# Table lookup stage of a two-layer kernel: repeating the indices with TensorE instead of over memory

## Chip, cores and metric

The kernel runs on the 8 cores of one Trainium2 chip as one launch. The metric is the device time in microseconds of the slowest core. Three runs of the kernel before: median 382.79 us (380.59 to 383.33).

## The reference, cut to what matters

Input x is 4 x 1024 tokens of 256 features. Layer 0: xn = layernorm(x); x + attention0(xn) + ffn0(xn). Layer 1: the same pattern with 16-head softmax attention and a routed mixture of 8 experts. The change lies in layer 0 alone:

```python
def _ghost_linear(x, idx, lut):        # lut has 16 entries
    w = lut[idx]
    return jnp.einsum('bsh,oh->bso', x, w)
gate = _ghost_linear(x, gate_idx, lut)     # gate_idx, up_idx: 688 x 256
up = _ghost_linear(x, up_idx, lut)
h = jax.nn.silu(gate) * up
return _ghost_linear(h, down_idx, lut)     # down_idx: 256 x 688
# attention0: query, keys, values = lin(h, Wq), lin(h, Wk), lin(h, Wv);
# qw = exp(lin(query, Wqa) * scale), divided by its cumsum; pooled_query = cumsum(qw * query); ...
```

## The kernel before

Two cores share a batch; each works on all 1024 tokens in two blocks of 512. All of layer 0 is done in pairs of float32r values (a high part, copied by ScalarE, and a low part, the rest, by VectorE), with three matmuls for each product (`split3`, lines 53 to 55).

*The lookup stage* turns 128 x 4288 indices into float weights without a gather. The indices are cut into nine slices of 432 to 512 columns (`LOOKUPS`). Of each slice, every row is needed on four neighbouring partitions, where partition 4r+e holds table entry e of a quad. For each of the four quads of the 16-entry table VectorE makes a 0/1 mask (line 726: index == entry, 4 x 464 columns of bf16), and TensorE multiplies it with a small table, 12 matmuls of 32 columns of weights (line 433, `look_up`), adding up in one of four banks. Four masks may be ahead (`MASKS`, semaphores `mask_ok`, `mask_used`). `keep` (ScalarE, line 591) and `keep_low` (VectorE, line 732) take a finished slice out of PSUM.

*How the indices come.* `load_raw` loads int32 indices, `convert` (ScalarE, line 585) makes bf16 of them, `store_rows` (line 320) writes them to memory and `load_indices` (line 328) reads every row four times into `region`. The nine slices go in five chunks: one slice, then four times two. All DMAs are issued by SP's queue, in order, so each wait in it holds up what stands behind.

*Around it.* Every engine's queue is an order written out by hand. Between the masks VectorE does the statistics of the layernorm, the low parts of the turned tokens (`turned_low`), of the weights (`weight_low`), of the queries (`split_low`); ScalarE the square roots, `normalise`, `turned_high`, `weight_high`, `query`, `split_high`, `exponential`; TensorE the transposes (`turn`), `bias_of_norm`, and the projections of Q and its second weights QA, at the places given by `TURNS`, `QUERIES` and `SECONDS` as (slice, quad). GpSimd makes `ident`, `eye`, and the routing masks for layer 1 (lines 134 to 147). After the last `keep_low` VectorE does the running sums (`sum_up`), then the first `reciprocal` (line 787); TensorE goes on with `gate_and_up(0)`. Raw weights lie in `stage`; `load_ahead` loads weights of layer 1 into `region` and the tile `qkv` (`spare_sb`) once the last mask is made.

Of the kernel before, what the change touches and what calls it, by code (L numbers as in the profile page):

```python
# [79 lines left out]
def build(nc, a, out):  # L80
    with ExitStack() as whole:
# [40 lines left out]
        idx_rows = [nc.dram_tensor(f"idx_rows{c}", [QUARTER, 4 * n], BF16) for c, n in enumerate(CHUNK_COLS)]  # L122
# [48 lines left out]
CHUNKS = [(0,), (1, 2), (3, 4), (5, 6), (7, 8)]  # L171
# [23 lines left out]
def run_layer0(nc, a, idx_rows, spare_sb, scope, sem, x_sb, order, ident, mean, var, rstd, shift, stat_raw, eps_col, routing, region,  # L195
# [7 lines left out]
    def indices(c):  # L203
# [55 lines left out]
    def acc(j):  # L259
# [38 lines left out]
    TURNS = {(0, 3): [(0, 0), (0, 1), (0, 2), (0, 3)], (2, 1): [(1, 0)], (2, 2): [(1, 1)], (2, 3): [(1, 2), (1, 3)]}  # L298
    QUERIES = {(2, 3): [0, 1, 2, 3]}
    SECONDS = {(3, 1): [0], (3, 3): [1], (4, 3): [2, 3]}  # L300

    @block.sync
    def _(sp):
# [5 lines left out]
        def load_raw(c):  # L309
            halves = [slice(h * HALF_P, (h + 1) * HALF_P) for h in range(2)]  # L310
            for i in CHUNKS[c]:
                lo, n = LOOKUPS[i]
                at = column_in_chunk(i)
                for h in range(2):
                    sp.dma_start(raw_idx[c][halves[h], at:at + n], a["idx"][0:HALF_P, h, lo:lo + n]
                                 ).then_inc(raw_idx_in[c % 2], 16)

        def store_rows(c):
            sp.wait_ge(converted, c + 1)
            sp.dma_start(idx_rows[c].ap().rearrange("r (j f) -> j r f", j=4), row_idx[c]).then_inc(row_idx_out[c % 2], 16)  # L320

        def load_indices(c):

            sp.wait_ge(*rows_stored(c))
            if c >= 2:
                sp.wait_ge(*indices_arrived(c - 2))
            copies = idx_rows[c].ap().rearrange("r (e f) -> r e f", e=1).broadcast_to([QUARTER, 4, 4 * CHUNK_COLS[c]])
            sp.dma_start(indices(c).rearrange("p j f -> p (j f)"), copies).then_inc(idx_in[c % 2], 16)
# [1652 lines left out]
```

## Time and profile before

| | |
|---|---|
| median of 3 runs | 382.79 us |
| profiled execution, its time | 381.68 us |
| its span, slowest core (5) | 379.7 us |
| spans of the 8 cores | 376.2 to 379.7 us |
| granted TensorE clock, core 5 | 0.946 |
| busy in the span: PE, DVE, ACT, POOL | 83%, 67%, 50%, 33% |

The span goes from the first to the last instruction of a core; the time of the execution holds 2.0 us more. PE is TensorE, DVE VectorE, ACT ScalarE, POOL GpSimd; PEld is TensorE's loading of weights; SPq is SyncE's queue, which issues DMAs. A granted clock of 1.00 is 2.4 GHz, 0.50 is 1.2 GHz. The lookup stage lasts from the start to about 80 us, the rest of layer 0 to about 167 us, and layer 1 to the end.

### The profile page before, as it was taken

The numbers are of one execution on the slowest core, as the hardware profiler recorded it, in microseconds if no ns is written. First come the engines' busy times: TensorE is split into PE (matmuls) and PEld (weight loads), VectorE is DVE, ScalarE is ACT, GpSimd is POOL, SyncE is SP. The second block draws the span as 40 slices with busy tenths as digits, with TensorE's granted clock in tenths as the row PEclk, the third lists the DMA queues.
The fourth block names the chain that finished last, engine by engine and source line by source line (L and its number), as shares of the span: only waits on it lengthen the run. The fifth ranks groups of instructions, "written<-read, shape, count | busy, mean of one in ns | idle before, by whom it ended". The sixth has DMA issues, their size and how long they took to land.

```text
span 379.7 us, 5454 instructions; the slowest of 8 cores (376.2 to 379.7 us)
## 1 busy us (share of the span) xinstructions
PE 317.0 (83%) x1979; PEld 199.3 (52%) x1979; DVE 252.9 (67%) x400; ACT 188.1 (50%) x335; POOL 126.5 (33%) x128
## 2 busy tenths in 40 slices
PE   0078969796998997958994989989899999998975
PEld 0043735464776786856973867777523323322224
DVE  3567735889979599373579576777698888850004
ACT  2295742331344511437574424424477777787671
POOL 8400000038626453406975658646301001010000
PEclk9998988899699898996989899999999999999999
DMA  4976281059000000007059992000000000000001
GB/s 87 254 195 185 52 237 58 2 148 293 24 0 0 2 1 3 0 9 210 0 180 195 176 183 45 0 2 0 1 2 1 3 0 4 0 1 3 0 0 57
DMA packets 21608, 24.79 MB, mean 65 GB/s; under 512 B 3774, under 2 KB 18766, under 8 KB 21582
## 3 DMA queue, kind: packets, MB, share of 16 engines
q1 hardware_dynamic: 21582, 24.44, 26.5%
q8 instruction: 16, 0.26, 0.3%
q14 instruction: 10, 0.08, 0.1%
HBM read 20.41 MB, written 3.98 MB: 64 GB/s over the span
## 4 chain that ended last, share of the span: by engine, by line
PE 37%; DVE 7%; ACT 4%; POOL 4%; issue 2%; DMA 1%; ACTq 0%; DVEq 0%; POOLq 0%
PE ps L1432 8%; PE ps L1414 7%; PE ps L1422 5%; PE ps L1344 2%; PE ps L53 2%; PE ps L54 2%; PE ps L55 2%; POOL k_stack L1272 2%; PE ps L1389 2%; PE ps L1393 2%; PE ps L1391 2%; ACT parts L1608 2%; ACT parts L1624 1%; DVE half_max L1727 1%; DVE equal L1764 1%
## 5 line engine op out<-in xcount | busy, mean ns | idle before, releaser
L1608 ACT ACTIVATE parts<-ps 128x512 f32<-128x512 f32 x128 | 65.8, 600 | 23.2 <-PE ps L1414 23.2
L1817 DVE TENSOR_REDUCE half_max<-ps 128x1 f32<-128x512 f32 x90 | 56.0, 682 | 8.2 <-PE ps L1422 8.0
L433 PE MATMUL ps<-mask,table 128*32 128x464 bf16 (+2 forms) x432 | 30.7, 441 | 26.4 <-DVE mask L726 26.3
L1414 PE MATMUL ps<-q_stack,k_stack 99*128 99x512 bf16 x128 | 45.3, 382 | 4.6 <-ACT parts L1608 3.2
L388 POOL TENSOR_TENSOR stage<-stage 128x512 f32<-128x512 f32 x8 | 14.7, 1856 | 72.1 <-DVE stage L776 72.1
L433 PEld LDWEIGHTS ps<-mask,table 128*32 128x32 bf16 x432 | 11.9, 111 | 42.3 <-issue 24.8
L1432 PE MATMUL ps<-parts,v_sb 128*32 128x512 f32 x256 | 34.1, 605 | 0.1
L1727 DVE TENSOR_REDUCE half_max<-ps 128x1 f32<-128x512 f32 x38 | 26.1, 687 | 12.1 <-PE ps L1344 12.1
L1422 PE MATMUL ps<-k_stack,q_stack 96*128 96x512 bf16 x90 | 33.7, 380 | 0.4 <-DVE half_max L1817 0.4
L1414 PEld LDWEIGHTS ps<-q_stack,k_stack 99*128 99x128 bf16 x128 | 11.7, 97 | 39.2 <-ACT parts L1608 24.7
L53 PE MATMUL ps<-xt_hi,gu_hi 128*128 128x512 f32 (+2 forms) x56 | 27.8, 496 | 2.7 <-DVE qkv L1748 2.7
L787 DVE RECIPROCAL stage<-stage 128x512 f32<-128x512 f32 x8 | 26.7, 3342 | 0.0
L726 DVE TENSOR_SCALAR mask<-region,entry 128x1856 bf16<-128x1856 bf16 (+2 forms) x36 | 23.7, 710 | 4.3 <-PE ps L433 2.5
L53 PE MATMUL ps<-xt_hi,f_hi 128*116 128x512 f32 (+1 forms) x48 | 20.3, 424 | 4.5 <-DVE hid L768 4.5
L381 POOL TENSOR_TENSOR hid_lo<-hid,hid_hi 116x512 fp32r<-116x512 f32 (+1 forms) x12 | 16.3, 1361 | 21.4 <-ACT hid_hi L652 21.4
L54 PE MATMUL ps<-xt_hi,gu_lo 128*128 128x512 f32 (+2 forms) x56 | 22.1, 395 | 0.0
L1254 POOL TENSOR_TENSOR m_parts<-neg_max,zeros 128x16 bf16<-128x16 f32 x4 | 0.9, 220 | 63.6 <-DVE neg_max L1813 63.6
L55 PE MATMUL ps<-xt_lo,gu_hi 128*128 128x512 f32 (+2 forms) x56 | 22.0, 393 | 0.0
L1235 POOL TENSOR_TENSOR hid_parts<-qkv,hid_parts 128x512 fp32r<-128x512 f32 (+1 forms) x13 | 17.2, 1321 | 13.3 <-ACT hid_parts L1601 13.3
L1824 DVE RECIPROCAL inv<-ps 128x16 f32<-128x16 f32 x4 | 1.0, 258 | 30.9 <-PE ps L1441 30.9
L54 PE MATMUL ps<-xt_hi,f_lo 128*116 128x512 f32 (+1 forms) x48 | 20.0, 417 | 0.0
L55 PE MATMUL ps<-xt_lo,f_hi 128*116 128x512 f32 (+1 forms) x48 | 19.8, 414 | 0.0
(239 smaller groups left out, 775.3 us busy)
## 6 DMA issues: line engine op xcount, KB each, us to landing
k_stack<-k_parts SPq DMA_DIRECT2D x24, 128.0 KB, 5.0
region<-idx_rows SPq DMA_DIRECT2D x2, 976.0 KB, 8.4
k_parts<-parts SPq DMA_DIRECT2D x4, 384.0 KB, 2.6
q_stack<-q_parts SPq DMA_DIRECT2D x24, 64.0 KB, 5.0
region<-in_gate_w SPq DMA_DIRECT2D x2, 704.0 KB, 8.9
region<-in_up_w SPq DMA_DIRECT2D x2, 704.0 KB, 7.1
dn<-in_down_w SPq DMA_DIRECT2D x1, 1408.0 KB, 9.4
x_sb<-in_x SPq DMA_DIRECT2D x2, 512.0 KB, 6.2
```

The source lines that it names most:

```text
L53: pe.matmul(out, w_hi, x_hi, start=first, stop=False, skip_group_check=True)
L54: pe.matmul(out, w_lo, x_hi, start=False, stop=False, skip_group_check=True)
L55: return pe.matmul(out, w_hi, x_lo, start=False, stop=last, skip_group_check=True)
L433: ins = pe.matmul(ps[j * QUARTER:(j + 1) * QUARTER, i % LOOK_BANKS, 0:cols], table[:, r, quad, :], mask[:, n % MASKS, j, 0:cols], start=(q ...
L726: dve.tensor_scalar(mask[:, m % MASKS, :, 0:n], indices(c)[:, :, lo:lo + n], entry[:, quad:quad + 1], None, ALU.is_equal).then_inc(mask_ok, 1)
L787: dve.reciprocal(sums[:, u, :], sums[:, u, :]).then_inc(recip_ok, 1)
L1414: pe.matmul(ps[:, n % 3, :], k_stack[hg][0:ROWS + PART, j, s * P:(s + 1) * P], q_stack[hg][0:ROWS + PART, j, :], start=True, stop=True).th ...
L1422: pe.matmul(ps[:, max_bank(g, u), :], q_stack[g][0:ROWS, j, qt * P:(qt + 1) * P], k_stack[g][0:ROWS, j, kh * BLK:(kh + 1) * BLK], start=Tr ...
L1432: ins = pe.matmul(o_ps[32 * j:32 * j + VW, :], v_sb[:, s, h, :], probs[:, s % 2, j, :], start=(s == 0), stop=(s == KT - 1))
L1608: act.activation(probs[:, s % 2, j, :], ps[:, (HG * t + j) % 3, :], ACT.Exp, scale=1.0 / HD ** 0.5).then_inc(exp_ok, 1)
L1727: dve.tensor_reduce(half_max[:, u // HU, u % HU:u % HU + 1], misc, AX.X, ALU.max, negate=True).then_inc(first_reduced, 1)
L1817: dve.tensor_reduce(half_max[:, g % 2, u:u + 1], ps[:, max_bank(g, u), :], AX.X, ALU.max, negate=True).then_inc(reduced, 1)
```

## The change

The indices of slices 0 to 3 no longer go over memory. GpSimd makes a 0/1 matrix `pick` of 128 x 512; a matmul of its quarter j with the converted rows gives every row of that quarter four times (`spread`: four matmuls a slice, into banks 4 to 7), and ScalarE or VectorE copies the result as bf16 to where the masks read it (`take_spread`: two banks a copy; VectorE has the second half of slice 0 and both halves of slice 3). Slices 4 to 8, in three chunks, still go over memory. The raw weights K, KA and V move from `stage` to `spare_sb`, and are loaded once the four spreads are done. `weight_high` no longer waits for the bias matmuls, and ScalarE does a small Sqrt first. The orders of all queues are new: the statistics come after the first masks; transposes, queries and second queries stand one to two slices later; the split of the second block of queries and the exponentials come after the weights K, KA, V; `sum_up(0, 0)` stands between the last masks and the first half of `gate_and_up(0)` within the last slice. The diff, cut to its core (adapted are also the semaphore counts, the places in `stage` of the raw indices and the wait for `root`):

```diff
-CHUNKS = [(0,), (1, 2), (3, 4), (5, 6), (7, 8)]
+CHUNKS = [(0,), (1,), (2,), (3,), (4,), (5, 6), (7, 8)]
+BY_PE = 4
+BY_DVE = ((0, 1), (3, 0), (3, 1))
...
+    pick = stage[:, 3 * KD * BLK:3 * KD * BLK + 2 * P].bitcast(BF16)
+    late = spare_sb[:].rearrange("p k (w o) -> p w k o", w=3)
+    w_raw = {w: stage[:, lo:lo + KD * D].rearrange("p (k o) -> p k o", k=KD)
+             for w, lo in ((WQ, 2 * NU * BLK - KD * D), (WQA, 2 * NU * BLK + CHUNK_COLS[6]))}
+    w_raw.update({w: late[:, n] for n, w in enumerate((WK, WKA, WV))})
...
+    def taken(c, half):
+        by_dve = (c, half) in BY_DVE
+        n = sum(((k, h) in BY_DVE) == by_dve for k in range(c + 1) for h in range(2) if (k, h) <= (c, half))
+        return spread_dve if by_dve else spread_act, n
...
-    TURNS = {(0, 3): [(0, 0), (0, 1), (0, 2), (0, 3)], (2, 1): [(1, 0)], (2, 2): [(1, 1)], (2, 3): [(1, 2), (1, 3)]}
-    QUERIES = {(2, 3): [0, 1, 2, 3]}
-    SECONDS = {(3, 1): [0], (3, 3): [1], (4, 3): [2, 3]}
+    TURNS = {(2, 3): [(0, 0), (0, 1), (0, 2), (0, 3)], (4, 1): [(1, 0), (1, 1), (1, 2), (1, 3)]}
+    QUERIES = {(4, 3): [0, 1, 2, 3]}
+    SECONDS = {(5, 3): [0, 1], (6, 3): [2, 3]}
+    SPREADS = {(0, 3): 2, (1, 3): 3}
...
         load_raw(0)
         load_raw(1)
-        store_rows(0)
+        load_raw(2)
         sp.dma_start(x_sb[:, 0:TT, :], rows[:, 0:TT, :]).then_inc(x_first_in, 16)
+        load_raw(3)
         sp.dma_start(x_sb[:, TT:NT, :], rows[:, TT:NT, :]).then_inc(x_second_in, 16)
-        load_indices(0)
-        store_rows(1)
-        load_raw(2)
+        sp.wait_ge(converted, 1)
+        load_raw(4)
+        sp.wait_ge(converted, 2)
+        load_raw(5)
         sp.dma_start(ln_g[:], a["ln_g"]).then_inc(w_first_in, 16)
         sp.dma_start(ln_b[:], a["ln_b"]).then_inc(w_first_in, 16)
         load_weights(("q", "qa"), w_first_in)
-        load_indices(1)
-        store_rows(2)
-        load_raw(3)
-        load_raw(4)
-        load_indices(2)
-        store_rows(3)
         store_rows(4)
+        load_raw(6)
+        load_indices(4)
+        store_rows(5)
+        store_rows(6)
+        load_indices(5)
+        load_indices(6)
+        sp.wait_ge(spread_in_ps, 2 * BY_PE)
         load_weights(("k", "ka", "v"), w_in)
-        load_indices(3)
-        load_indices(4)
         sp.dma_start(order[:], a["order"]).then_inc(order_in, 16)
         wait(sp, mask_ok, NL * QUADS)
+        sp.wait_ge(w_lo_ok, 5)
         load_ahead(sp)
...
+        pool.memset(pick[:], 1.0).then_inc(picks_ok, 1)
+        pool.wait_ge(picks_ok, 1)
+        pool.affine_select(out=pick[:], in_=pick[:], compare_op=ALU.is_ge, fill=0.0, base=0,
+                           pattern=[[1, 4 * P]], channel_multiplier=-4).then_inc(picks_ok, 1)
+        pool.wait_ge(picks_ok, 2)
+        pool.affine_select(out=pick[:], in_=pick[:], compare_op=ALU.is_ge, fill=0.0, base=3,
+                           pattern=[[-1, 4 * P]], channel_multiplier=4).then_inc(picks_ok, 1)
...
+        def spread(c, half):
+            if half == 0:
+                pe.wait_ge(converted, c + 1)
+            if c:
+                pe.wait_ge(*taken(c - 1, half))
+            for j in (2 * half, 2 * half + 1):
+                ins = pe.matmul(ps[:, 4 + j, 0:CHUNK_COLS[c]], pick[:, j * P:(j + 1) * P], row_idx[c], start=True, stop=True)
+            ins.then_inc(spread_in_ps, 1)
+        pe.wait_ge(picks_ok, 3)
+        for c in range(2):
+            spread(c, 0)
+            spread(c, 1)
         pe.wait_ge(table_ok, 1)
         for i in range(NL):
             for step in range(QUADS):
                 look_up(i, step)
+                if (i, step) in SPREADS:
+                    spread(SPREADS[i, step], 0)
+                    spread(SPREADS[i, step], 1)
+                if i == NL - 1 and step >= 2:
+                    gate_or_up(0, 0, step - 2)
                 for b, t in TURNS.get((i, step), ()):
-                    if (b, t) == (0, 2):
-                        bias_of_norm(WQ)
                     turn(b, t)
                 for u in QUERIES.get((i, step), ()):
                     project(WQ, *UNITS0[u])
                 for u in SECONDS.get((i, step), ()):
                     second_queries(*UNITS0[u])
-                if (i, step) == (6, 1):
+                if (i, step) == (3, 3):
+                    bias_of_norm(WQ)
+                if (i, step) == (7, 3):
                     bias_of_norm(WK)
                     bias_of_norm(WV)
-        gate_and_up(0)
+        gate_or_up(0, 1, 0)
+        gate_or_up(0, 1, 1)
...
+        def take_spread(c, half):
+            act.wait_ge(spread_in_ps, 2 * c + half + 1)
+            j = slice(2 * half, 2 * half + 2)
+            act.activation(indices(c)[:, j, :], ps[:, 4 + 2 * half:6 + 2 * half, 0:CHUNK_COLS[c]], ACT.Copy
+                           ).then_inc(taken(c, half)[0], 1)
...
-                act.wait_ge(bias_ps, (1 + (WQ, WK, WV).index(w)) * KD)
...
+        act.wait_ge(constants, 1)
+        act.activation(small[:, 0, 0:1], eps_col[:], ACT.Sqrt).then_inc(root, 1)
         convert(0)
+        take_spread(0, 0)
         convert(1)
+        take_spread(1, 0)
+        take_spread(1, 1)
+        convert(2)
+        take_spread(2, 0)
+        take_spread(2, 1)
+        convert(3)
         act.wait_ge(*stats_kept)
-        act.wait_ge(constants, 1)
         act.activation(small[:, 0, :], var[:], ACT.Sqrt, bias=eps_col[:]).then_inc(root, 1)
+        convert(4)
         act.wait_ge(stat_step, 3)
         act.activation(small[:, 2, :], small[:, 1, :], ACT.Sqrt, bias=eps_col[:]).then_inc(root, 1)
         act.wait_ge(stat_step, 4)
         normalise(0)
-        convert(2)
+        convert(5)
         keep(0)
-        for t in range(2 * KD - 1):
+        keep(1)
+        for t in range(2 * KD):
             turned_high(0, t)
+        convert(6)
+        keep(2)
+        act.wait_ge(w_first_in, 6 * 16)
         weight_high(WQ)
-        act.wait_ge(w_first_in, 6 * 16)
         weight_high(WQA)
-        turned_high(0, 2 * KD - 1)
         normalise(1)
-        keep(1)
-        turned_high(1, 0)
-        turned_high(1, 1)
-        convert(3)
-        keep(2)
-        turned_high(1, 2)
-        turned_high(1, 3)
+        keep(3)
+        for t in range(2 * KD):
+            turned_high(1, t)
+        keep(4)
         act.wait_ge(bias_ok, 2)
         for c in range(KD):
             query(0, c)
             split_high(0, 0, c)
-        convert(4)
         for c in range(KD):
             query(1, c)
-        keep(3)
-        for c in range(KD):
-            exponential(0, 0, c)
-        for c in range(KD):
-            split_high(0, 1, c)
-        keep(4)
-        for c in range(KD):
-            exponential(0, 1, c)
         keep(5)
         act.wait_ge(w_in, 6 * 16)
         weight_high(WK)
         weight_high(WKA)
         weight_high(WV)
+        for c in range(KD):
+            exponential(0, 0, c)
+        for c in range(KD):
+            split_high(0, 1, c)
         keep(6)
+        for c in range(KD):
+            exponential(0, 1, c)
         keep(7)
...
+        take_spread(0, 1)
+        all_spread(0)
+        masks(0, range(QUADS))
+        all_spread(1)
+        masks(1, (0, 1))
         dve.wait_ge(x_first_in, 16)
         statistics(0, x_rows)
+        masks(1, (2, 3))
         dve.wait_ge(x_second_in, 16)
         statistics(1, x_rows)
         dve.wait_ge(x_rows, NT)
         stats_of(dve)
-        dve.wait_ge(*indices_arrived(0))
-        masks(0, (0,))
-        dve.wait_ge(root, 1)
+        all_spread(2)
+        masks(2, (0,))
+        dve.wait_ge(root, 2)
...
-        masks(0, (1, 2))
-        dve.wait_ge(root, 2)
+        masks(2, (1,))
+        dve.wait_ge(root, 3)
...
-        masks(0, (3,))
+        take_spread(3, 0)
+        take_spread(3, 1)
+        masks(2, (2, 3))
+        all_spread(3)
+        masks(3, (0, 1))
         keep_low(0)
-        for t in range(2 * KD - 1):
+        keep_low(1)
+        masks(3, (2, 3))
+        for t in range(2 * KD):
             turned_low(0, t)
+        keep_low(2)
         dve.wait_ge(w_first_in, 6 * 16)
         bias_of(WQ)
         weight_low(WQ)
         bias_of(WQA)
         weight_low(WQA)
-        turned_low(0, 2 * KD - 1)
-        dve.wait_ge(*indices_arrived(1))
-        masks(1, range(QUADS))
-        masks(2, (0, 1))
-        keep_low(1)
-        masks(2, (2, 3))
+        dve.wait_ge(*indices_arrived(4))
+        masks(4, range(QUADS))
+        keep_low(3)
         for t in range(2 * KD):
             turned_low(1, t)
-        keep_low(2)
+        dve.wait_ge(*indices_arrived(5))
+        masks(5, (0, 1))
+        keep_low(4)
         for c in range(KD):
             split_low(0, 0, c)
-        dve.wait_ge(*indices_arrived(2))
-        masks(3, range(QUADS))
-        masks(4, (0, 1))
-        for c in range(KD):
-            split_low(0, 1, c)
-        keep_low(3)
-        masks(4, (2, 3))
-        dve.wait_ge(*indices_arrived(3))
-        masks(5, (0, 1))
-        keep_low(4)
         masks(5, (2, 3))
         masks(6, (0, 1))
         keep_low(5)
         masks(6, (2, 3))
         dve.wait_ge(w_in, 6 * 16)
-        bias_of(WK)
+        bias_of(WKA)
         weight_low(WK)
-        bias_of(WKA)
         weight_low(WKA)
-        bias_of(WV)
         weight_low(WV)
-        dve.wait_ge(*indices_arrived(4))
+        for c in range(KD):
+            split_low(0, 1, c)
+        dve.wait_ge(*indices_arrived(6))
         masks(7, (0, 1))
         keep_low(6)
         masks(7, (2, 3))
+        dve.wait_ge(constants, 2)
+        sum_up(0, 0, 0)
         masks(8, (0, 1))
+        sum_up(0, 0, 1)
+        bias_of(WK)
+        bias_of(WV)
         keep_low(7)
         masks(8, (2, 3))
-        dve.wait_ge(constants, 2)
         keep_low(8)
-        for c in range(KD):
-            sum_up(0, 0, c)
+        dve.wait_ge(w_lo_ok, 5)
         reciprocal(0, 0, 0)
```

## Rows read from the trace of the kernel before

**Rows 1.** Timeline of the start: start us, us, engine, line, what [idle before <-releaser]
```profile
1.81 3.70 SPq L315 DMA_DIRECT2D stage<-in_idx  x6
...
6.29 0.59 ACT L585 ACTIVATE qkv<-stage 128x464 bf16<-128x464 int32 x1 [4.20 <-DMA stage<-in_idx]
...
11.02 0.61 SPq L328 DMA_DIRECT2D region<-idx_rows  x1
...
13.41 2.78 DVE L816 BATCH_NORM_STATS2 stats<-x_sb 128x6 f32<-128x256 f32 x8 [4.94 <-DMA x_sb<-in_x]
...
17.44 0.70 DVE L726 TENSOR_SCALAR mask<-region,entry 128x1856 bf16<-128x1856 bf16 x1 [0.54 <-DMA region<-idx_rows]
...
18.29 4.83 PE L433 MATMUL ps<-mask,table 128*32 128x464 bf16 x48 [18.29 <-DVE mask L726]
```

**Rows 2.** Busy time in windows: stretch, its length, then each engine's busy us
```profile
8.60:17.40 8.80, 0.00 (x0) 0.00 (x0) 3.43 (x14) 2.60 (x3) 5.14 (x4) 1.00 0.94 243
...
17.40:82.50 65.10, 54.49 (x554) 30.97 (x555) 43.68 (x82) 34.23 (x60) 1.26 (x1) 0.90 0.46 123
```

**Rows 3.** Cores: span and mean granted clock
```profile
core 0: 379.4 us, clock 0.951
...
core 5: 379.7 us, clock 0.946
```

**Rows 4.** Timelines of cores 0 and 5: the first reciprocal of VectorE
```profile
83.70 3.35 DVE L787 RECIPROCAL stage<-stage 128x512 f32<-128x512 f32 x1
...
82.50 3.35 DVE L787 RECIPROCAL stage<-stage 128x512 f32<-128x512 f32 x1
```

**Rows 5.** Timeline of TensorE after the lookup stage
```profile
95.76 0.75 PE L53 MATMUL ps<-xt_hi,f_hi 128*116 128x512 f32 x1 [4.51 <-DVE hid L768]
```

**Rows 6.** Groups: busy us, mean ns | idle before; last line: ns min/median/max
```profile
L726 DVE TENSOR_SCALAR mask<-region,entry 128x1856 bf16<-128x1856 bf16 x20 | 13.0, 697 | 3.1 <-PE ps L433 2.5 <-DMA region<-idx_rows 0.5
...
L732 DVE TENSOR_TENSOR f_lo<-ps,f_hi 128x464 fp32r<-128x464 f32 x5 | 3.2, 638 | 5.1 <-ACT f_hi L591 5.1
...
L732 DVE TENSOR_TENSOR f_lo<-ps,f_hi 128x512 fp32r<-128x512 f32 x3 | 2.1, 688 | 2.9 <-ACT f_hi L591 2.9
...
L591 ACT ACTIVATE f_hi<-ps x9: 531/557/599, 23.7 to 78.5; 128x464 fp32r<-128x464 f32 x5, 128x512 fp32r<-128x512 f32 x3, 128x432 fp32r<-128x432 f32 x1
```

**Rows 7.** Timeline of GpSimd and VectorE in the first 14 us
```profile
1.25 0.30 POOL L367 TENSOR_SCALAR_AFFINE_SELECT ident<-ident 128x128 f32<-128x128 f32 x1 [0.23 <-POOL ident L365]
...
5.08 1.35 POOL L144 TENSOR_SCALAR_AFFINE_SELECT expert_of<-expert_of 32x1408 bf16<-32x1408 bf16 x1
...
5.18 1.27 DVE L823 TENSOR_TENSOR lut_rest<-lut,lut_parts 128x4 f32<-128x4 f32 x1
...
6.48 0.17 DVE L825 CAST lut_parts<-lut_rest 128x4 bf16<-128x4 f32 x1
...
12.59 1.35 POOL L147 TENSOR_SCALAR_AFFINE_SELECT expert_of<-expert_of 32x1408 bf16<-32x1408 bf16 x1
```

**Rows 8.** Timelines of SP's queue and of VectorE at the late indices
```profile
48.67 3.09 SPq L328 DMA_DIRECT2D region<-idx_rows  x2
...
52.76 1.29 DVE L762 TENSOR_TENSOR c_lo<-stage,c_hi 128x512 fp32r<-128x512 f32 x2 [5.00 <-ACT c_hi L633]
...
57.01 1.42 DVE L726 TENSOR_SCALAR mask<-region,entry 128x2048 bf16<-128x2048 bf16 x2 [1.19 <-DMA region<-idx_rows]
```

**Rows 9.** Windows at two idle stretches of TensorE; the granted clock is third from last
```profile
51.80:55.20 3.40, 0.10 (x4) 0.00 (x0) 2.44 (x5) 1.44 (x3) 0.00 (x0) 0.80 0.89 272
...
55.20:60.40 5.20, 5.14 (x30) 2.94 (x31) 3.99 (x7) 0.56 (x1) 0.00 (x0) 0.50 0.59 197
...
69.20:71.10 1.90, 0.01 (x4) 0.01 (x4) 1.90 (x6) 0.56 (x2) 0.00 (x0) 0.96 0.00 0
...
71.10:74.30 3.20, 3.20 (x36) 1.38 (x40) 3.20 (x6) 0.00 (x0) 0.00 (x0) 0.50 0.02 5
...
74.30:76.00 1.70, 1.70 (x40) 0.83 (x32) 0.68 (x2) 0.53 (x1) 0.00 (x0) 0.99 0.00 0
```

More of the change, by code:

```diff
@@ L120, in load_ahead @@
                     sp.dma_start(gu[:, w, k, NX * FX:F1], a[shared_w][rows, :]).then_inc(raw_in["gu"], 16)
-        idx_rows = [nc.dram_tensor(f"idx_rows{c}", [QUARTER, 4 * n], BF16) for c, n in enumerate(CHUNK_COLS)]
+        idx_rows = [nc.dram_tensor(f"idx_rows{c}", [QUARTER, 4 * n], BF16) for c, n in enumerate(CHUNK_COLS[BY_PE:])]
         with ExitStack() as layer0:
@@ L315, in load_raw @@
                     sp.dma_start(raw_idx[c][halves[h], at:at + n], a["idx"][0:HALF_P, h, lo:lo + n]
[L316 removed]
+                                 ).then_inc(raw_idx_in[c % 4], 16)
         def store_rows(c):
             sp.wait_ge(converted, c + 1)
[L320 removed]
+            sp.dma_start(idx_rows[c - BY_PE].ap().rearrange("r (j f) -> j r f", j=4), row_idx[c]
+                         ).then_inc(rows_stored(c)[0], 16)
         def load_indices(c):
             sp.wait_ge(*rows_stored(c))
[L325 removed]
+            if c >= BY_PE + 2:
                 sp.wait_ge(*indices_arrived(c - 2))
[L327 to L328 removed]
+            copies = idx_rows[c - BY_PE].ap().rearrange("r (e f) -> r e f", e=1).broadcast_to([QUARTER, 4, 4 * CHUNK_COLS[c]])
+            sp.dma_start(indices(c).rearrange("p j f -> p (j f)"), copies).then_inc(indices_arrived(c)[0], 16)
         def load_weights(names, sem_in):
@@ L444, in turn @@
                 wait(pe, x_lo_ok, t + 1)
-            elif t == 3:
-                wait(pe, bias_ok, 1)
+                if t == 3:
+                    wait(pe, bias_ok, 1)
             for j in range(TT):
@@ L455, in bias_of_norm @@
                 pe.wait_ge(w_first_in, 6 * 16)
+                pe.wait_ge(x_lo_ok, 2 * KD)
             else:
@@ L460, in bias_of_norm @@
                 for k in range(KD):
-                    ins = pe.matmul(ps[:, bias_bank(w), w * KD + c:w * KD + c + 1], w_raw[:, w, k, c * P:(c + 1) * P],
+                    ins = pe.matmul(ps[:, bias_bank(w), w * KD + c:w * KD + c + 1], w_raw[w][:, k, c * P:(c + 1) * P],
                                     ln_b[:, k:k + 1], start=(k == 0), stop=(k == KD - 1), skip_group_check=True)
@@ L727, in masks, with take_spread, all_spread @@
                                   ALU.is_equal).then_inc(mask_ok, 1)
+        def take_spread(c, half):
+            dve.wait_ge(spread_in_ps, 2 * c + half + 1)
+            j = slice(2 * half, 2 * half + 2)
+            dve.tensor_copy(indices(c)[:, j, :], ps[:, 4 + 2 * half:6 + 2 * half, 0:CHUNK_COLS[c]]
+                            ).then_inc(taken(c, half)[0], 1)
+        def all_spread(c):
+            for half in range(2):
+                dve.wait_ge(*taken(c, half))
         def keep_low(i):
@@ L967, in _ @@
         half = slice(0, TT)
-        dve.wait_ge(root, 3)
+        dve.wait_ge(root, 4)
         dve.reciprocal(rstd[:, half], small[:, 0, half]).then_inc(stat_step, 1)
```

33 lines of the change are left out of this document (17 added, 16 removed).

## The prediction

> **What bounds the kernel now.** I read the page's slices first, then the timeline of the start, the busy time in windows, the waits, and last the time after the lookup stage on several cores. TensorE's first matmul starts at 18.29 us, because the first mask starts at 17.44 us, because the first indices come from memory only then: loaded as int32, converted by ScalarE at 6.29, stored, issued again as a fourfold load at 11.02, landed some 6.4 us later [rows 1]. From 17.4 to 82.5 us VectorE is busy 43.7 of 65.1 us [rows 2]: some 21 us of waiting in a stage whose 36 masks alone are some 23 us of VectorE [rows 6]. The stage is an alternation of VectorE (masks, low parts) and TensorE, with holes made by the order of the queues and by late indices. The reader is to see that what ends it is VectorE's queue, not a sum over TensorE.
>
> The end of the stage is the first reciprocal of VectorE (line 787): after it the cores need a nearly fixed time. It starts at 83.70 and 82.50 us on cores 0 and 5, whose spans are 379.4 and 379.7: they end 295.7 and 297.2 us after it [rows 3, 4]. TensorE stands idle for 4.51 us before 95.76 for VectorE's product, so VectorE, not TensorE, carries the stage's end into the rest [rows 5]; the part behind it should shift as a whole. So the forecast is the start of that reciprocal, plus 297.2 for core 5, plus the 2.0 us by which the profiled execution's time (381.68) is longer than its span (379.7). That execution is 1.1 us under the median of the runs, 382.79, inside their spread.
>
> **The change, part by part.** Unit costs. A copy of 464 or 512 columns out of PSUM with a low part takes VectorE 638 or 688 ns, 1.04 ns a column, so its copy of 928 index columns (take_spread) is about 1.12 us [rows 6]. ScalarE takes 531 to 599 ns for 432 to 512 columns, 0.85 ns a column: 0.95 us for 928, 1.03 for 1024 [rows 6]. A mask is 0.65 us of queue time (13.0 us for 20) [rows 6]. The new matmuls move 464 to 512 columns in one pass: at the lower clock a group of four narrow matmuls of a lookup takes 0.39 us of issue (4.83 us for 48 matmuls) [rows 1], so about 0.4 us each before the clock rises and 0.2 after; 16 of them are 3.2 to 6.4 us of TensorE.
>
> *Start.* convert(0) ends at 6.9. Two matmuls, ready for readers at about 8.1, two more at 8.9. The picks on GpSimd are a memset and two selects of 512 columns; a select of 128 columns takes 0.30 us and one of 1408 takes 1.35 [rows 7]. I take 0.65 each: ready before 4 us; even at 1.35 each they are ready at 5.6, before convert(0) ends, and cost the path nothing, but they push all later GpSimd work back by some 1.9 us. VectorE copies its half from 8.9 to 10.0, and ScalarE's half is there by 9.1. First mask at 10.0 instead of 17.44.
>
> *VectorE's work.* It was busy 3.43 us between 8.6 and 17.4 and 43.68 us from there to the reciprocal [rows 2]. All of this stays (sum_up(0,0) and the statistics are only moved inside), and three copies are added, 3.3 us: 50.4 us. Starting at 8.9 it could not end before 59.3.
>
> *Waits that remain.* I walked the queues with these durations. Slice 1: ScalarE does take(0,0), convert(1), take(1,0), take(1,1) and ends at 12.6; VectorE then waits for TensorE to free the fourth mask (1.0 us, TensorE's four lookup steps of slice 0 run at 1.17 us each, 11.3 to 16). Statistics fit behind it; x is issued earlier, behind four more small loads instead of behind a store, and had landed by 13.4 before [rows 1]. Slice 2's spread waits behind slice 0's lookups, 15.8 to 16.8, its copies end at 18.35, its first mask is at 19.4; slice 3's copies are VectorE's from 22.0 to 24.2 and its masks end at 29.5. Then turned_low, the weights of Q, and slice 4's masks at 34.9. These indices go over memory: converted at 20.4, stored, issued again at about 24.6, landed 6.4 us later at 31: hidden. Slices 5 and 6: their load stands in SP's queue behind store_rows(6), which waits for convert(6) behind keep(0), keep(1) and four turned_high on ScalarE, about 30.6; issue 31.3, and 8.3 us to land as the pair before (48.67 to 57.01) [rows 8] is 39.7, against a need at 41: hidden by 1.3 us only. If that cover is gone each us late is a us lost. VectorE waits 1.3 us for the c_hi pieces of queries (43 to 45), 0.8 us for WK's high part behind keep(5), 1.2 us for the second pair of c_hi behind table load and exponentials on ScalarE at 53.7, and small ones beside. The queue comes to keep_low(8) at 67.8 and to the reciprocal at 68.4. That is 59.5 us for 50.4 us of work: 9.1 us of waits against 21.4 before. The old 5.00 us wait of c_lo for ScalarE and the 1.19 us wait for indices go with it [rows 8].
>
> *Moved parts.* weight_high no longer waits for bias matmuls; its late weights are loaded behind load_indices(6), landed by about 43, needed at 49. `sp.wait_ge(w_lo_ok, 5)` before the layer 1 load is met before the last mask. gate_or_up(0,0) in the last two steps takes 1.4 us off TensorE afterwards, where it has 4.51 us of slack: nothing. sum_up(0,0) is inside the 50.4. The early Sqrt takes a table load off a place where ScalarE was idle: nothing.
>
> *Clock.* After TensorE's idle stretches of 3.4 and 1.9 us the granted clock was 0.50 (1.2 GHz) for the next 5.2 and 3.2 us of work [rows 9]; such an event costs half of that, 1.6 to 2.6 us of TensorE. My walk leaves TensorE idle for 2.8 us (22.1 to 24.9), 2.5 (33.1 to 35.6) and 2.2 (54.1 to 56.3), three events, 4.8 to 7.8 us of TensorE time. VectorE runs at most four masks ahead, so part comes through: from 0 to 7.8, I take 4.
>
> *GpSimd.* The first masks (10 to 17 us) now run beside the routing selects, four of which remain after 10 us when all are pushed back (the last one started at 12.59 and would start at about 14.5) [rows 7]. Before, no mask ran beside GpSimd work. A tiny VectorE operation with two inputs beside a select took 1.27 us, ending when the select did, while a one-input cast on the same four columns just after took 0.17 [rows 7]. A mask has one input, but is wide. Bounds: 0 and 4 x 1.35 = 5.4 us; I take 2.5, near the middle, since the rows point both ways.
>
> The Trainium skill, page "SBUF — State Buffer", section "Who interferes with whom", says that tensor_scalar can enter a mode that takes the port pair shared with GpSimd for the whole instruction, and that the second to issue blocks fully. The trace agrees for two-input operations (1.27 us) and has no mask to show it; by the rule the sum would be about 2.9 us longer, by the cast's row 2.5 us shorter.
>
> Sum: 68.4 + 4 + 2.5 = 74.9 us for the reciprocal, 7.6 us before the old 82.50. 74.9 + 297.2 + 2.0 = 374.1; I say 374.0.
>
> **Rivals.**
> *A. All hidden.* No clock loss and no blocking: 68.4 + 299.2 = 367.6. For it: VectorE has work of its own in each of TensorE's holes. Against: the measured 0.50 stretches after holes no longer than these.
>
> *B. Masks blocked in full.* Each of the first masks waits for one select and each select for one mask: 5.4 us, 77.8 + 299.2 = 377.0. For it: the 1.27 us row, and the skill's rule above. Against: the cast. Statistics and waits between masks would also let GpSimd through.
>
> *C. Indices late.* If ScalarE reaches convert(6) late, load_indices(5) and (6) land late; everything behind masks(5) waits. With 4 us more, 78.9 + 299.2 = 378.1, with 5 more 379.1. For it: only 1.3 us of cover, and a queue in which one load stands behind two stores. Against: any delay of convert(6) by clock or port delays the need too.
>
> *D. The change does not bring its early start.* Spreads, copies and converts pass four times between three engines, and slices 1 to 3 come at this chain's pace: if each of the four handoff rounds takes 2 us more than walked, 74.9 + 8 = 82.9: 382.1, no change.
>
> *E. Slower: TensorE stays at 1.2 GHz.* Masks arrive singly, 0.65 us apart, and a step at the higher clock needs 0.51 us (40 matmuls in 1.70), so TensorE is never quite full; if the clock is not raised, a step costs 1.07 us (36 in 3.20) [rows 9] and TensorE becomes the bound. For the 32 steps after slice 0 that is 16 us at 0.5 each: 70.9 (the sum without its clock term) + 16 + 299.2 = 386.1, and 390.5 with half of what the 48 projection matmuls would add (9 us). It takes the whole gain from 11.6 us of such loss without cover. Against: from 71.1 to 74.3 us TensorE was fed by single masks, and the clock rose behind it [rows 9].
>
> **How the numbers follow.** Forecast as summed (370 to 376.5): 0.50. A (below 370): 0.18. B: 0.12. C: 0.09. D: 0.07. E: 0.04. One per cent of 382.8, 3.8 us, is about what a measurement of this kernel can tell from no change. Faster by over 1% (below 379.0): forecast, A, B and most of C, 0.87; within 1%: D and the rest of C, 0.09; slower: 0.04. Range: the walk's 367.6 less one for overlooked slack, to C's upper 379: 366.5 to 379.5, leaving out parts of A, D and E, less than 2 in 10.
>
> **What the profile after would show.** First mask at about 10 us, first lookup matmul at 11.3; spread copies of 0.95 us on ScalarE and 1.1 us on VectorE; masks of the first 17 us longer than 0.8 us or spaced by selects if B; masks(5) waiting for the DMA of region if C; granted clock 0.50 in three short stretches if the clock term is right, throughout if E; the first reciprocal at 75 us and 296 to 297 us after it. The forecast is wrong if the rest after the reciprocal grows, or if VectorE waits for much more or less than 16 us between its first index copy and the reciprocal.

## The result and the profile after

The changed kernel takes 372.85 us (median of 4 runs, 372.60 to 373.11) against 381.75 us of the kernel before beside it: a ratio of 0.976, 95% interval 0.973 to 0.979. Forecast were 374.0 us and a range of 366.5 to 379.5. The profiled execution took 373.11 us with a span of 371.1 us on its slowest core, 6. In some executions the cores of one die take several per cent longer at a lower granted clock, whatever the kernel; times and ratios here are of the others.

VectorE after the change, from its timeline (start us, us, engine, line, what, count, and in brackets the idle time before with its releaser):

```profile
9.99 7.98 DVE L785 TENSOR_SCALAR mask<-region,entry 128x1856 bf16<-128x1856 bf16 x6
17.89 1.39 DVE L887 BATCH_NORM_STATS2 stats<-x_sb 128x6 f32<-128x256 f32 x4
...
42.60 0.69 DVE L827 TENSOR_TENSOR xt_lo<-ps,xt_hi 128x512 fp32r<-128x512 f32 x1 [1.58 <-ACT xt_hi L671]
...
45.77 1.41 DVE L785 TENSOR_SCALAR mask<-region,entry 128x2048 bf16<-128x2048 bf16 x2
...
65.60 2.42 DVE L785 TENSOR_SCALAR mask<-region,entry 128x2048 bf16<-128x2048 bf16 x2
...
69.91 1.88 DVE L785 TENSOR_SCALAR mask<-region,entry 128x2048 bf16<-128x2048 bf16 x2
74.34 0.69 DVE L803 TENSOR_TENSOR f_lo<-ps,f_hi 128x512 fp32r<-128x512 f32 x1 [2.55 <-ACT f_hi L646]
74.95 3.34 DVE L858 RECIPROCAL stage<-stage 128x512 f32<-128x512 f32 x1
```

The first mask starts at 9.99 us instead of 17.44 [rows 1], the reciprocal that ends the stage at 74.95 instead of 82.50 [rows 4]. The slowest core is not the whole story: over the eight cores the reciprocal stood between 80.36 and 83.70 us (median 81.1) and now stands between 73.62 and 74.95 (median 74.1). The cores ended 3.3 us apart and now end 1.3 apart, and since the time is that of the slowest core, this is part of the gain: over seven executions of the kernel before and four of the changed one the slowest core's span went from 379.7 to 371.1 us, 8.6 less, the median core's from 377.5 to 370.3, 7.2 less.

But the first six masks take 7.98 us, 1.33 each, where a mask took 0.65 [rows 6]. GpSimd's timeline of the same time points at a cause, which the experiments try:

```profile
9.77 1.35 POOL L144 TENSOR_SCALAR_AFFINE_SELECT expert_of<-expert_of 32x1408 bf16<-32x1408 bf16 x1
11.19 1.64 POOL L147 TENSOR_SCALAR_AFFINE_SELECT expert_of<-expert_of 32x1408 bf16<-32x1408 bf16 x1
12.89 1.65 POOL L144 TENSOR_SCALAR_AFFINE_SELECT expert_of<-expert_of 32x1408 bf16<-32x1408 bf16 x1
14.61 1.64 POOL L147 TENSOR_SCALAR_AFFINE_SELECT expert_of<-expert_of 32x1408 bf16<-32x1408 bf16 x1
...
65.68 1.80 POOL L415 TENSOR_TENSOR stage<-stage 128x512 f32<-128x512 f32 x1 [49.43 <-DVE stage L847]
```

Selects now come one per 1.7 us instead of one per 1.42, and so do the masks beside them: the two engines take turns. The first product of GpSimd at 65.68, released by the sum that was moved ahead of the last masks, does the same to the pair of masks at 65.60 (2.42 us instead of 1.41), and the second one, at 69.30, to the last pair (1.88 us).

VectorE's busy time from its first index copy to the reciprocal, in one window:

```profile
8.70:74.95 66.25, 55.71 (x99) 0.92 0.40 108
```

55.7 us of work, as the profile counts a blocked instruction, and 10.5 us of waits, against 21.4 us of waits between first mask and reciprocal before [rows 2]. The windows around two of TensorE's holes (columns as in [rows 9]; the granted clock is third from last), and the lookups behind them in its timeline, with a third hole last:

```profile
25.50:27.70 2.20, 0.00 (x0) 0.00 (x0) 2.20 (x4) 2.20 (x6) 0.00 (x0) 0.92 0.81 194
27.70:29.90 2.20, 2.16 (x24) 0.77 (x24) 2.20 (x4) 2.19 (x4) 0.00 (x0) 0.50 0.84 184
...
36.00:38.40 2.40, 0.02 (x4) 0.02 (x6) 2.31 (x7) 2.40 (x6) 0.00 (x0) 0.83 0.73 183
38.40:40.80 2.40, 2.40 (x24) 0.74 (x24) 2.18 (x4) 1.95 (x5) 0.00 (x0) 0.50 0.80 269
40.80:44.40 3.60, 3.60 (x20) 3.27 (x16) 1.70 (x4) 1.79 (x3) 0.00 (x0) 0.50 0.69 249
```

```profile
27.74 2.75 PE L460 MATMUL ps<-mask,table 128*32 128x512 bf16 x24 [2.28 <-DVE mask L785]
...
38.38 2.51 PE L460 MATMUL ps<-mask,table 128*32 128x464 bf16 x24 [2.40 <-DVE mask L785]
...
61.60 0.47 PE L53 MATMUL ps<-c_hi,w_hi 128*128 128x512 f32 x1 [1.83 <-ACT c_hi L687]
```

The clock fell to 1.2 GHz behind two holes, for some 2.2 and 6.0 us, not behind three.

### The profile page after: what moved, and what is told of

The parts are those of the page before. It is cut to its first block, busy times and chain, and to the rows that moved or that the text cites. A ratio compares the mean times of both kernels' runs of the same rounds, so it can differ in the third digit from the quotient of the medians.

```text
span 371.1 us, 5498 instructions; the slowest of 8 cores (368.1 to 371.1 us)
## 1 busy us (share of the span) xinstructions
PE 321.1 (87%) x1995; PEld 199.3 (54%) x1995; DVE 259.2 (70%) x403; ACT 191.7 (52%) x342; POOL 128.1 (35%) x131
## 4 chain that ended last, share of the span: by engine, by line
PE 38%; DVE 7%; ACT 4%; POOL 4%; issue 2%; DMA 1%; ACTq 0%; DVEq 0%; POOLq 0%
PE ps L1508 8%; PE ps L1490 7%; PE ps L1498 5%; PE ps L1420 2%; PE ps L53 2%; PE ps L54 2%; PE ps L55 2%; POOL k_stack L1348 2%; PE ps L1465 2%; ACT parts L1684 2%; PE ps L1469 2%; PE ps L1467 2%; ACT parts L1700 1%; DVE half_max L1803 1%; DVE equal L1840 1%
## 5 line engine op out<-in xcount | busy, mean ns | idle before, releaser
L460 PE MATMUL ps<-mask,table 128*32 128x464 bf16 (+2 forms) x432 | 29.9, 420 | 7.4 <-DVE mask L785 7.4
L785 DVE TENSOR_SCALAR mask<-region,entry 128x1856 bf16<-128x1856 bf16 (+2 forms) x36 | 29.5, 867 | 0.3 <-PE ps L460 0.2
L460 PEld LDWEIGHTS ps<-mask,table 128*32 128x32 bf16 x432 | 10.7, 104 | 24.4 <-DVE mask L785 13.5
```

What stands on the lines that cost most here:

```text
L460: ins = pe.matmul(ps[j * QUARTER:(j + 1) * QUARTER, i % LOOK_BANKS, 0:cols], table[:, r, quad, :], mask[:, n % MASKS, j, 0:cols], start=(q ...
L785: dve.tensor_scalar(mask[:, m % MASKS, :, 0:n], indices(c)[:, :, lo:lo + n], entry[:, quad:quad + 1], None, ALU.is_equal).then_inc(mask_ok, 1)
```

## The experiments

All start from the changed kernel. Ratios are to the kernel before, timed beside each. "The reciprocal" is VectorE's first, on the slowest core of the profiled execution. That core is another one in each run, and the cores differ by 1 us and more, so small differences are read from the median of the eight cores, in the table at the end of this section.

**The changed kernel again.** 

> The changed kernel once more, unedited, as the neighbour of the runs beside it. Expected 372.9 us, VectorE's first reciprocal at 75 us on the slowest core.

Measured: 373.05 us, ratio 0.9769 (0.9750 to 0.9788), reciprocal at 74.88. It is the measure for the three runs beside it.

**Do masks and selects exclude each other, and does it cost time?**

```diff
-    for r in range(PART):
-        rows = expert_of[r * LANE:(r + 1) * LANE, :]
+    routing_rows(pool, routing, ready, 0, 1)
+
+def routing_rows(pool, routing, ready, first, end):
+    for r in range(first, end):               # one part of three: two selects of six
+        rows = routing[0][r * LANE:(r + 1) * LANE, :]
```

> Four of the six selects of expert_of on GpSimd are left out, those that run beside the first masks, so the routing of layer 1 is computed from a wrong matrix; nothing else is changed. Theory B (a mask and a select exclude each other for the whole instruction): masks of 0.65 us instead of one per 1.71 us, the six before the statistics done at about 14.3 us instead of 18.0 (TensorE at 1.2 GHz frees the fourth mask only then), first reciprocal at 71 to 72 us instead of 75, time 369 to 370. Rival (the chain spread, take_spread, convert sets the pace of slices 2 and 3, blocked masks are hidden): first masks shorter too, but reciprocal at 74 us or later, time 372 or more. Rival (masks were long for another reason, such as the DMA traffic at that time): six masks still take 8 us.

Measured: 369.30 us, ratio 0.9674 (0.9656 to 0.9691). Timeline of VectorE:

```profile
9.58 3.34 DVE L790 TENSOR_SCALAR mask<-region,entry 128x1856 bf16<-128x1856 bf16 x5
13.28 0.70 DVE L790 TENSOR_SCALAR mask<-region,entry 128x1856 bf16<-128x1856 bf16 x1 [0.36 <-PE ps L465]
13.89 1.40 DVE L892 BATCH_NORM_STATS2 stats<-x_sb 128x6 f32<-128x256 f32 x4
...
69.72 3.34 DVE L863 RECIPROCAL stage<-stage 128x512 f32<-128x512 f32 x1
```

The kernel leaves out four selects, so the routing of layer 1 comes from an incomplete matrix. Theory B holds: the statistics start 4.0 us earlier (13.89 for 17.89), and 3.75 us of time go. DMA traffic, the other suspect, was the same: the engines' mean share lay between 0.84 and 1.04 from 8 to 16 us, in the changed kernel between 0.92 and 1.04. On the slowest core the reciprocal moved by 5.2 us, below the 71 to 72 that I expected, but that is this core: at the median of the cores it moved by 3.6 us, as the time did.

**Can the selects be hidden?** The edit above, and behind GpSimd's first two products:

```diff
         times(0, 0)
         times(0, 1)
+        wait(pool, mask_ok, NL * QUADS)
+        wait(pool, times_ok, 2)
+        routing_rows(pool, routing, routing_ready, 1, PART)   # the four selects
         weighted(0, 0)
```

> The same four selects are kept, but moved behind the two first products of GpSimd and behind the last mask. If the selects can be hidden there: start as in the run with four left out, time within 0.5 us of it, 369 to 371. If they hold up weighted(0, 0) and the products after it: up to 3 us more than that, 372 to 373.

Measured: 369.23 us, ratio 0.9669 (0.9649 to 0.9689). GpSimd was idle there, and its next work starts on time:

```profile
67.27 1.35 POOL L149 TENSOR_SCALAR_AFFINE_SELECT expert_of<-expert_of 32x1408 bf16<-32x1408 bf16 x1 [1.29 <-DVE mask L793]
...
71.53 1.35 POOL L152 TENSOR_SCALAR_AFFINE_SELECT expert_of<-expert_of 32x1408 bf16<-32x1408 bf16 x1
73.87 1.29 POOL L425 TENSOR_TENSOR stage<-stage 128x512 f32<-128x512 f32 x1 [0.99 <-DVE stage L866]
```

The four selects cost nothing at their new place; the collision at the start is worth 1% of the kernel.

**Is the early start worth anything, when the masks are blocked and work is put between them?**

```diff
         take_spread(0, 1)
+        dve.wait_ge(x_first_in, 16)
+        statistics(0, x_rows)
+        dve.wait_ge(x_second_in, 16)
+        statistics(1, x_rows)
+        dve.wait_ge(x_rows, NT)
+        stats_of(dve)
         all_spread(0)
```

> VectorE does the statistics of x before the first mask, as in the kernel before; the spreads and all else stay. First mask then at about 17 us, when GpSimd is done, so no mask is blocked. Theory S (the early start buys only what blocked masks and inserted work cost again): reciprocal within 1.5 us of 75, time 372 to 374. Rival (slices 2 and 3 come through a chain of TensorE at 1.2 GHz and ScalarE that now starts later): slice 2's masks at 26 instead of 22.6 us, reciprocal at 78 to 79, time 376 to 377. Rival (the early start carries in full): first mask 7 us later, reciprocal at 81 us or later, 379. I expect the second.

Measured: 376.95 us, ratio 0.9874 (0.9857 to 0.9891). Timeline of VectorE:

```profile
18.89 3.15 DVE L785 TENSOR_SCALAR mask<-region,entry 128x1856 bf16<-128x1856 bf16 x5
...
27.41 0.75 DVE L785 TENSOR_SCALAR mask<-region,entry 128x2048 bf16<-128x2048 bf16 x1 [2.09 <-ACT region L639]
...
79.32 3.34 DVE L858 RECIPROCAL stage<-stage 128x512 f32<-128x512 f32 x1
```

No mask is blocked, yet 3.9 us are lost. Slice 2's first mask is 4.8 us later (27.41 for 22.57); 2.1 of these are VectorE's wait for the chain through TensorE, whose first 48 lookup matmuls take 4.83 us, and ScalarE's copies, as the second theory said. So, with the masks blocked as they are, an early start by 8.9 us is worth 3.9. Where the early masks are not blocked, in the two runs before this one, it is worth 7.7 us: 369.3 against 376.95.

**What are the new orders worth without TensorE's part?** Spread, pick and take_spread are out; all nine slices go over memory in the old chunks, with SP's queue in the old manner (though the weights of Q now stand behind the second load of indices) and the statistics before the first mask; the orders of the other queues are kept. The diff is mostly deletions.

```diff
-CHUNKS = [(0,), (1,), (2,), (3,), (4,), (5, 6), (7, 8)]
-BY_PE = 4
+CHUNKS = [(0,), (1, 2), (3, 4), (5, 6), (7, 8)]
+BY_PE = 0
...
-        all_spread(3)
+        dve.wait_ge(*indices_arrived(2))
         masks(3, (0, 1))
```

> The new orders with all nine slices' indices over memory, in the five chunks of the kernel before; no spread, no pick, statistics before the first mask. It shows what the orders are worth without TensorE's part. My walk: first mask at 17.4 us, slices 1 and 2 landed at 23.5, slice 3's chunk at 34 where the changed kernel makes those masks at 27 to 32; reciprocal at about 79.5, time 377 to 378, so orders 4 us and TensorE's part 5 us of the gain. Rival (orders alone carry the gain): reciprocal at 76 or less, 374. Rival (new orders are worth nothing without early indices): 82.5 or more, 381 to 383.

Measured: 382.10 us, ratio 1.0026 (0.9995 to 1.0057): my walk missed by 4 us, and the last rival holds. Timelines of SP's queue and of VectorE:

```profile
11.59 0.57 SPq L337 DMA_DIRECT2D idx_rows<-qkv  x1
...
21.32 0.56 SPq L346 DMA_DIRECT2D region<-idx_rows  x1
```

```profile
27.29 5.47 DVE L763 TENSOR_SCALAR mask<-region,entry 128x1856 bf16<-128x1856 bf16 x8 [4.93 <-DMA region<-idx_rows]
39.27 1.31 DVE L763 TENSOR_SCALAR mask<-region,entry 128x1856 bf16<-128x1856 bf16 x2 [6.51 <-DMA region<-idx_rows]
```

I had slices 1 and 2 landed at 23.5 us; their load is issued only at 21.3, when their own store is done, issued at 11.6 just behind 1 MB of x. (In the kernel before the same two stand at 11.68 and 19.44 us.) VectorE then waits 4.9 and 6.5 us for indices, and its reciprocal comes at 85.50, 3 us later than before the change; the time did not grow by as much because the rest is shorter, 294.7 us instead of 297.2. So these orders are worth nothing without the early indices. Early indices with the old orders were not tried. The cores end 4.4 us apart again (81.06 to 85.50).

**What is the low clock worth?**

```diff
+                if (i, step) == (4, 0):
+                    pe.wait_ge(kept_lo, 2)
+                    keep_busy(1, 16)      # transposes of ident into a free bank
                 look_up(i, step)
+                if (i, step) == (2, 1):
+                    keep_busy(3, 16)
```

> From the changed kernel, TensorE does 16 transposes of the identity, about 2.2 us, into a free bank in each of its two holes of 2.3 and 2.4 us, ahead of which its clock was 1.00 and after which it was 0.50. Theory (the clock term comes through where VectorE waits): both stretches at 0.50 vanish; the first is hidden behind VectorE's masks, the second made VectorE wait 1.6 us for the transposes, so the reciprocal is 2 to 2.6 us earlier, 72.5 to 73, time 370.5 to 371. Rival (all of the clock's cost is hidden): stretches vanish, time 372.5 to 373. Rival (filler is not enough to hold the clock, or delays the real work): 373 or more.

Measured: 370.22 us, ratio 0.9707 (0.9667 to 0.9748). TensorE's timeline, then VectorE's:

```profile
25.33 1.96 PE L575 MATMUL ps<-ident 128*128 128x128 f32 x16
27.68 1.50 PE L460 MATMUL ps<-mask,table 128*32 128x512 bf16 x24 [0.39 <-DVE mask L795]
...
37.80 1.39 PE L460 MATMUL ps<-mask,table 128*32 128x464 bf16 x24 [0.59 <-DVE mask L795]
```

```profile
40.44 2.49 DVE L837 TENSOR_TENSOR xt_lo<-ps,xt_hi 128x512 fp32r<-128x512 f32 x4 [0.31 <-ACT xt_hi L681]
...
72.19 3.34 DVE L868 RECIPROCAL stage<-stage 128x512 f32<-128x512 f32 x1
```

Two pairs of lookup steps take 1.50 and 1.39 us instead of 2.75 and 2.51, and the wait of 1.58 us becomes 0.31. Both stretches at 0.50 are gone, and the reciprocal is 2.8 us earlier (2.7 at the median): the first theory.

**The moved sums.**

```diff
-        sum_up(0, 0, 0)
         masks(8, (0, 1))
-        sum_up(0, 0, 1)
...
         keep_low(8)
         dve.wait_ge(w_lo_ok, 5)
+        sum_up(0, 0, 0)
+        sum_up(0, 0, 1)
```

> From the changed kernel, the two running sums sum_up(0, 0) go back behind the last keep_low. They take 2.6 us of VectorE, but inside the stage they also release GpSimd's first two products, beside which two pairs of masks took 2.42 and 1.88 us instead of 1.41 each. Theory (port): the reciprocal starts only 1 us later, 76, time 373.5 to 374.2, and the last masks take 1.41 us a pair again. Rival (those masks were long for another reason): they stay long, reciprocal at 77.5, time 375.5.

Measured: 376.42 us, ratio 0.9872 (0.9835 to 0.9908). The masks are as the port theory says, the reciprocal is 0.5 us later than its 76:

```profile
65.22 1.42 DVE L785 TENSOR_SCALAR mask<-region,entry 128x2048 bf16<-128x2048 bf16 x2 [1.07 <-PE ps L460]
...
69.31 1.41 DVE L785 TENSOR_SCALAR mask<-region,entry 128x2048 bf16<-128x2048 bf16 x2
...
76.53 3.35 DVE L858 RECIPROCAL stage<-stage 128x512 f32<-128x512 f32 x1
```

The time is 2 us worse than it says. That lies behind the reciprocal, where 297.8 us follow instead of 296.2. Waits and windows there, of this kernel and then of the changed one:

```profile
PE ps L53 <- DVE hid L839: 4.8, 1, 4.8
90.00:100.00 10.00, 10.00 (x42) 8.00 (x43) 10.00 (x8) 3.17 (x6) 5.41 (x5) 0.73 0.01 2
```

```profile
PE ps L53 <- DVE hid L839: 2.8, 2, 2.5
90.00:100.00 10.00, 8.78 (x45) 7.08 (x44) 10.00 (x9) 2.87 (x5) 4.98 (x4) 0.89 0.01 2
```

TensorE waits 4.8 us for the product in one piece instead of 2.5 at most, and its clock behind it is lower (0.73 for 0.89). Over the cores, the rest and the clock go together: five cores have 297.4 to 297.8 us behind the reciprocal at a mean granted clock of 0.945 to 0.950, three have 295.6 to 296.1 at 0.952 to 0.959. That this is the 1.6 us is argued from the rows, not tried.

**The gate half.**

```diff
-                if i == NL - 1 and step >= 2:
-                    gate_or_up(0, 0, step - 2)
...
-        gate_or_up(0, 1, 0)
-        gate_or_up(0, 1, 1)
+        gate_and_up(0)
```

> From the changed kernel, the first half of gate_and_up(0) goes back behind the last lookup step. The prediction gave this edit nothing. In the trace three of its matmuls stand ahead of the last lookup step, and VectorE waits 2.55 us for that step's result. Theory: the reciprocal is 0.7 us earlier, time 372.2 to 372.6. Rival (TensorE becomes the bound behind the stage by the 1.4 us that it gets back): 373.5 or more.

Measured: 372.14 us, ratio 0.9766 (0.9717 to 0.9815), reciprocal at 73.82 on core 7, whose span is 371.2. The reciprocal comes 1.1 us earlier (1.3 at the median), so the half step did cost the stage something, and the time is 0.9 us lower where the ratio is the same: worth nothing that this can tell.

**Gains together, and GpSimd's products late.** The first has both edits that gained. The second has the late selects, and holds GpSimd's first two products until the last mask; the third has all of it.

```diff
+        wait(pool, mask_ok, NL * QUADS)      # the second and the third
         times(0, 0)
         times(0, 1)
```

> The two edits that gained, together: four selects behind the last mask, and 16 identity transposes in each of TensorE's two holes. The first took 3.8 us off the changed kernel, the second 2.4 to 2.8. If VectorE's queue is the bound throughout and the two act at different places (masks of the first 17 us, the wait for transposes at 41 us), they add: 366.4 to 367, reciprocal at about 67. Rival (they share a cost, for instance the clock, which rises earlier when the masks are not blocked): 368 or more.

> Four selects late, and GpSimd's first two products also held until the last mask is made, so that nothing of GpSimd runs beside any mask. Theory (port): the last four masks take 1.41 us a pair instead of 2.42 and 1.88. But VectorE waits 2.55 us for TensorE's last step right behind them, and TensorE was held by the second running sum's place only in part: time 0 to 0.8 us below the run with four selects late, 368.4 to 369.2. Rival (the products come too late for what follows): 370 or more.

> All three: four selects late, holes filled, first products behind the last mask. Expected 365.6 to 367, that is 0 to 0.8 us below the run with two of them.

Measured, in this order: ratios 0.9589 (0.9561 to 0.9617), 0.9641 (0.9615 to 0.9667) and 0.9583 (0.9548 to 0.9617); 367.03 us (two executions), 368.98 and 366.84 us. The first line is of the first, the others of the second:

```profile
67.61 3.34 DVE L876 RECIPROCAL stage<-stage 128x512 f32<-128x512 f32 x1
```

```profile
61.82 1.41 DVE L794 TENSOR_SCALAR mask<-region,entry 128x2048 bf16<-128x2048 bf16 x2
...
65.74 1.41 DVE L794 TENSOR_SCALAR mask<-region,entry 128x2048 bf16<-128x2048 bf16 x2
```

The two gains add: 3.8 and 2.8 us from 373.05 make 366.4, and at the median core the reciprocal is 6.5 us earlier, where the two gave 3.7 and 2.7. Late products free the masks (1.41 us a pair instead of 2.42 and 1.88): that the products blocked them is shown. The reciprocal comes 0.8 us earlier at the median for it, but the rest grows by 0.6, and the time gains nothing beyond the interval. The best version is the first or third, 6 us under the changed kernel and 4.1% under the one before.

*The reciprocal over the eight cores of each profiled execution, and what follows it to the end of the span, in us:*

| | slowest core | median | lowest to highest | median of the rest |
|---|---|---|---|---|
| before | 82.50 | 81.1 | 80.36 to 83.70 | 295.8 |
| changed | 74.95 | 74.1 | 73.62 to 74.95 | 296.1 |
| changed again | 74.88 | 74.2 | 73.66 to 75.07 | 295.2 |
| four selects out | 69.72 | 70.6 | 69.72 to 72.09 | 296.0 |
| four selects late | 70.35 | 70.6 | 69.95 to 71.19 | 295.9 |
| statistics first | 79.32 | 77.9 | 76.14 to 79.32 | 295.2 |
| all over memory | 85.50 | 82.5 | 81.06 to 85.50 | 294.6 |
| filled holes | 72.19 | 71.6 | 71.29 to 72.19 | 294.6 |
| sums back | 76.53 | 76.1 | 75.63 to 76.65 | 297.4 |
| gate half back | 73.82 | 72.9 | 72.62 to 73.83 | 295.8 |
| late and filled | 67.61 | 67.8 | 67.31 to 68.69 | 295.9 |
| late products | 70.31 | 69.8 | 69.10 to 70.44 | 296.4 |
| all three | 68.52 | 66.9 | 66.59 to 68.52 | 296.5 |

## Why the prediction was right, and where its terms were not

- *The mechanism and the place.* The reciprocal was forecast at 74.9 and came at 74.95. Behind it 296.2 us followed on the slowest core (297.2 taken), and 2.0 us outside the span: 373.1 for 374.1. The 297.2 was core 5's, the longest of the eight; the rest is fixed only to within 4 us, 294.1 to 297.8 over all runs and cores. And 74.95 is the latest core of this execution; the median is 74.1. The forecast walked one core and did not ask how far the cores lie apart, which the change itself reduced.
- *The start.* First mask 10.0 forecast, 9.99 measured; VectorE's copy of 928 columns 1.12 both; ScalarE's 0.95 both.
- *VectorE's work.* 50.4 us forecast. Of the 55.7 us that it was busy, 3.9 are blocked in the first six masks (7.98 us for 4.04 in the run without the four selects) and 1.5 in the last four (2.42 + 1.88 for 2.82): 50.3.
- *GpSimd, the mis-sized term.* I took 2.5 us between bounds of 0 and 5.4, since the cast beside a select had not been blocked [rows 7]. It was 5.4 us in all. At the start the masks were blocked at each turn, as rival B has it, but for 3.9 us where B had 5.4, and the run without the selects gave 3.75 us back. The other 1.5 us I had not seen: sum_up in the stage was costed by VectorE's time alone, and it releases GpSimd's products beside the last masks (of these, freeing the masks gave back 0.8 at the reciprocal and nothing in the time). The Trainium skill, "SBUF — State Buffer", section "Who interferes with whom", has tensor_scalar in its two-port mode and a GpSimd instruction exclude each other for a whole instruction. Here the trace agrees that they take turns, but not to the full length: a select and a mask together take 1.71 us, where one after the other they would take 1.42 + 0.65 = 2.07. The cast was the wrong row to set against it; the two-input row beside it (1.27 us) was the near one.
- *Waits and clock, mis-sized the other way.* 9.1 + 4 = 13.1 us forecast, 10.5 measured. The clock fell behind two holes, not three; the third, 1.8 us, kept it at 1.00 on all eight cores. Filling the two gave 2.8 us at the reciprocal, where I had 4. The sum as measured is 8.8 (start) + 50.3 + 5.4 + 10.5 = 75.0, as forecast it was 8.9 + 50.4 + 2.5 + 13.1 = 74.9: that it hit within 0.1 us is luck, two errors of about 3 us that cancel.
- *Late indices (rival C).* The load stood at 35.18 us, not 31.3, but the need was at 45.77, not 41: no wait, as argued, since what delays one delays the other.
- *gate_or_up for nothing* held for the time as far as its run can tell, though it cost the stage about 1 us. *sum_up* gave more than the stage showed, 3.4 us of time for 1.6 at the reciprocal.
- *Rival A, D and E* fell: holes did cost clock; the handoffs of slices 0 and 1 took what was walked (ScalarE was done with them at 12.2 us, 12.6 walked), and VectorE waited for none later; and the clock rose with masks coming singly.

## What to carry to other kernels

When VectorE's wide one-input operations on bf16 move to an earlier time, look at what GpSimd does then, and at what the moved step releases on GpSimd: the two take turns, and work of no urgency there (masks for a later layer) costs as much as work on the path. Where two engines alternate, add up the busiest queue's work, walk its waits, and see which single time hands the stage over; and fill the holes of TensorE behind which the granted clock fell with work that nobody reads, where a bank is free. A new order may be worth nothing without the early data that it was made for. And where the time is that of the slowest of several cores, compare all of them: a step that brings them closer together gains more than its own time, and the slowest core alone can show a shift that is only its own.

## What was not expected of the hardware

*The clock at the start.* TensorE worked at 1.2 GHz although the window from 8 to 18 us shows a granted clock of 1.00: in the changed kernel 12 matmuls of 464 columns took 1.35 us up to 18 us, and 12 of 512 columns 0.83 us at 23.5 us.

```profile
16.80 1.35 PE L460 MATMUL ps<-mask,table 128*32 128x464 bf16 x12 [0.36 <-DVE mask L785]
...
23.55 0.83 PE L460 MATMUL ps<-mask,table 128*32 128x512 bf16 x12
```

So here the clock of the first stretch must be read from durations. In the experiment without the four selects the masks came closer together, and a group of 48 such matmuls took 3.99 us, the next one 2.53: the clock rose within the first.

```profile
10.71 3.99 PE L465 MATMUL ps<-mask,table 128*32 128x464 bf16 x48
...
15.60 2.53 PE L465 MATMUL ps<-mask,table 128*32 128x464 bf16 x48
```

*One hole, two outcomes.* In the run with filled holes the third hole is left, 1.82 us on the slowest core, 5, as on core 4. On core 4 the clock stayed at 1.00; on core 5 it fell to 0.50 behind it, the matmuls from 59.65 us on took 0.60 us and more instead of 0.40, and this core's reciprocal is the latest of the eight (72.19 us, the others 71.29 to 71.61). What made the difference is open.
